# Attention with a gate and a routed feed-forward layer on one core: low parts of the weights moved to VectorE, sorted groups of 7, 9 and 8 tiles between pairs of dense tiles, and new orders of calls

## The chip, the cores and the metric

The kernel runs on one core of one Trainium2 chip. The metric is the device time of one execution in microseconds, as the median of several runs. The engines of a core are TensorE (PE in the profile, PEld its weight loads), VectorE (DVE), ScalarE (ACT), GpSimd (POOL) and SyncE (SP), which here only issues transfers.

## What is computed

The reference, cut to what matters (x is 4 x 1024 x 256, the context 4 x 77 x 256, all float32):

```python
x = x + tanh(g_xattn[0]) * xattn(layernorm(x), ctx, ctx, mask, Wq, Wk, Wv)      # one head, width 256
x = x + tanh(g_ffn[0]) * ffn(layernorm(x), P_w, U1, U2, U3, W1, W2, b2)

def ffn(x, ...):                       # xf is 4096 x 256, 12 experts, 3 chosen of 12
    xa = xf @ P_w.T
    C1, C2, C3 = (top3_softmax(xa @ U.T) for U in (U1, U2, U3))                   # zero off the top 3
    h = gelu(sum(C1[:, e:e+1] * (xf @ W1[e].T) for e in range(12)))
    return sum(C2[:, e:e+1] * (h @ W2[e].T) for e in range(12)) + C3 @ b2
```

## The kernel before, in words

The 4096 rows of x lie in SBUF as 32 tiles of 128 rows (`xb`). Each engine has a block with small functions, one per step, and a long list of calls of them; the list is the order of that engine's queue, and every call waits on counting semaphores for what it needs. An engine never goes past a waiting call. The lists are written out, so the order of the work is the lists and nothing else.

**Groups.** `GROUPS` cuts the tiles into groups, each sorted ("S") or dense ("D"): 2 D, 7 S, 9 S, 2 D, 7 S, 5 D. `STAGES` is the order in which the layers of the sorted groups run, `MEETS` the order of the gathers.

**Attention, per tile.** `xq` (SyncE) loads the turned tile and the mask; `sc` (TensorE) makes scores and router logits; `st` (VectorE) the masked scores and their maximum; `ex`, `zq` (ScalarE) the exponentials and a copy of the logits; `pt`, `pc`, `pv` turn the probabilities and multiply them by the values; `iv`, `x1`, `zc` (VectorE) scale and add. Then `mn`, `xc`, `sq` (ScalarE) centre the row, `tm`, `wt`, `tk` mark its top 3 in each of three routers. `n1` makes the statistics of the first norm and `r1`, `r2` (GpSimd) the inverse roots.

**Routing of a sorted group.** After its last tile: `so1` (VectorE) writes 0/1 choices, `rk` (TensorE) ranks them, `so2` and `so3` (VectorE, lines 875 to 934) place each chosen row into blocks of 128 rows of one expert, `bl`, `cp` hand the expert's column to TensorE, `zr`, `ez`, `so4` make the weights. `X` (GpSimd, line 493) then scatters each tile's rows three times into `sorted_in` in HBM, one indirect transfer per choice, after `cl` (SyncE) has cleared that tensor.

**Pairs.** Two blocks are a pair; a group of n tiles has 16 pairs for 7 and 19 for 9, so 51 pairs in a layer and 102 in all, numbered in the order of `STAGES`. For each: `ld` (SyncE) loads 256 KB, `tb` (TensorE, line 1159) turns it into `turn_ps`, `hi` (ScalarE) rounds it to float32r, `lo` (VectorE, line 1026) makes the rest, `mu` (TensorE, lines 1163 to 1165) multiplies in three passes, `ev` (ScalarE) copies out, `sto` (SyncE) stores 256 KB to `sorted_out`. `tb` of a pair waits for `lo` of the one before. The first `ld` of a group's layer waits for all its scatters.

**Gathers.** `meet` (GpSimd, line 512) gathers a tile's three rows. In layer one ("G") `c1`, `c2`, `ge` sum them with weights and apply gelu, and `Y` (line 521) scatters the result for layer two. In layer two ("F") `fi` (VectorE, line 1045) adds them to `xb`, and `ou` (SyncE) stores the tile. The first gather of a group waits until its last pair is stored.

**Dense tiles.** They take all 12 experts. `dT`, `xh`, `xl` turn and split the tile; `dense("m1", d, p)` multiplies it by two experts (six products of 512 columns, one chunk); `va`, `v1` (line 1065) add with weights; `hs`, `gd`, `hT`, `hh`, `hl` make the hidden row; `dense("m2", d, p)` and `v2` (line 1095), `od` do layer two. A dense tile has 12 chunks and nothing in HBM. Nine tiles are dense: 108 chunks. They stand in TensorE's list between the pairs.

**Bias.** `ct`, `cc`, `bi`, `bb` add the third router's bias for every tile.

**Weights.** `wl` (SyncE) loads two experts (512 KB) into a ring of two stages in `met`, `wh` (ScalarE, line 584) rounds them, and `wb` makes the low part (the rest): low parts 0 to `LOW_ON_POOL` - 1 on GpSimd (line 483), others on VectorE (line 821). Before, `LOW_ON_POOL` is 12, so all are on GpSimd. `wl(c)` waits for the low part c - 2, the dense chunks and the first pair for the low parts they read, and the first gather for the last.

Nothing else plans the order: there is no scheduler at run time.

## Time and profile before

| | us |
|---|---|
| median of the runs (3) | 514.91 (512.88 to 518.12) |
| profiled execution, its own time | 515.93 |
| its span, first to last instruction | 514.0 |
| mean granted TensorE clock | 0.93 of full |
| busy: TensorE / VectorE / GpSimd / ScalarE | 454.9 / 361.1 / 320.2 / 249.1 |
| moved by the queues | 125.08 MB, 243 GB/s |

The times of the steps come from the profiled execution. Its own time is 1.9 us over its span, for what lies before the first and after the last instruction, and 1.0 us over the median. A matmul's end is modelled in the records, so TensorE's busy share is high wherever matmuls follow each other closely.

### The profile page before, as it was taken

The numbers are of one execution on the slowest core, as the hardware profiler recorded it, in microseconds if no ns is written. First come the engines' busy times: TensorE is split into PE (matmuls) and PEld (weight loads), VectorE is DVE, ScalarE is ACT, GpSimd is POOL, SyncE is SP. The second block draws the span as 40 slices with busy tenths as digits, with TensorE's granted clock in tenths as the row PEclk, the third lists the DMA queues.
The fourth block names the chain that finished last, engine by engine and source line by source line (L and its number), as shares of the span: only waits on it lengthen the run. The fifth ranks groups of instructions, "written<-read, shape, count | busy, mean of one in ns | idle before, by whom it ended". The sixth has DMA issues, their size and how long they took to land.

```text
span 514.0 us, 9966 instructions
## 1 busy us (share of the span) xinstructions
PE 454.9 (88%) x2708; PEld 378.4 (74%) x2708; DVE 361.1 (70%) x1248; ACT 249.1 (48%) x646; POOL 320.2 (62%) x332
## 2 busy tenths in 40 slices
PE   5676855898899989999999799999999899899976
PEld 3544633576798877888889788888899788788655
DVE  2888798689967989755565566656557758774786
ACT  1376627554567695536844566535443433422100
POOL 3225457865776587777777777777777557700771
PEclk9957756588999999999999989999999999999998
DMA  6989889666798787877887889787979968952352
GB/s 208 371 259 312 285 286 357 213 190 201 253 303 262 216 266 240 252 252 248 271 275 250 261 273 286 254 250 243 272 248 279 283 203 267 267 174 83 112 137 68
DMA packets 104995, 125.08 MB, mean 243 GB/s; under 512 B 14312, under 2 KB 93040, under 8 KB 104944
## 3 DMA queue, kind: packets, MB, share of 16 engines
q1 hardware_dynamic: 91696, 88.26, 54.1%
q0 software_dynamic: 13248, 36.19, 23.1%
q8 instruction: 26, 0.43, 0.4%
q14 instruction: 25, 0.20, 0.1%
HBM read 62.02 MB, written 62.39 MB: 242 GB/s over the span
## 4 chain that ended last, share of the span: by engine, by line
POOL 28%; PE 25%; DVE 16%; issue 14%; DMA 12%; SPq 2%; ACT 2%; ACTq 0%; DVEq 0%; POOLq 0%
POOL met L512 13%; POOL sorted_in L521 11%; DMA met<-sorted_out,row_at 4%; POOL sorted_in L493 4%; PE prod_ps L1163 3%; PE turn_ps L1159 3%; PE ring_ps L1163 3%; PE att_ps L1243 3%; PE prod_ps L1165 3%; PE prod_ps L1164 3%; PE ring_ps L1164 2%; PE ring_ps L1165 2%; DMA sorted_out<-blocks 2%; PE att_ps L1230 2%; DMA met<-in_w_t 2%
## 5 line engine op out<-in xcount | busy, mean ns | idle before, releaser
L512 POOL DMA_INDIRECT met<-sorted_out,row_at x138 | 135.7, 983 | 82.0 <-issue 74.3
L1163 PE MATMUL prod_ps<-w_hi,block_hi 128*128 x408 | 121.7, 298 | 3.6 <-issue 2.0
L1164 PE MATMUL prod_ps<-w_lo,block_hi 128*128 x408 | 114.5, 281 | 0.0
L1165 PE MATMUL prod_ps<-w_hi,block_lo 128*128 x408 | 114.4, 281 | 0.0
L656 ACT ACTIVATE blocks<-prod_ps 128x512 f32<-128x512 f32 x102 | 60.6, 594 | 74.5 <-PE prod_ps L1165 68.9
L1026 DVE TENSOR_TENSOR block_lo<-turn_ps,block_hi 128x512 fp32r<-128x512 f32 x102 | 70.1, 687 | 32.7 <-ACT block_hi L648 32.4
L648 ACT ACTIVATE block_hi<-turn_ps 128x512 fp32r<-128x512 f32 x102 | 60.7, 596 | 51.6 <-PE turn_ps L1159 49.3
L493 POOL DMA_INDIRECT sorted_in<-xb,row_at x69 | 67.4, 976 | 28.4 <-issue 27.8
L1163 PEld LDWEIGHTS prod_ps<-w_hi,block_hi 128*128 128x128 f32 x408 | 77.1, 189 | 9.6 <-issue 8.2
L521 POOL DMA_INDIRECT sorted_in<-hid,row_at x69 | 68.1, 987 | 22.8 <-issue 20.1
L1164 PEld LDWEIGHTS prod_ps<-w_lo,block_hi 128*128 128x128 f32 x408 | 77.6, 190 | 1.1
L1165 PEld LDWEIGHTS prod_ps<-w_hi,block_lo 128*128 128x128 f32 x408 | 77.1, 189 | 0.0
L1159 PE MATMUL turn_ps<-ident,blocks 128*128 128x128 f32 x408 | 62.6, 276 | 11.8 <-DVE block_lo L1026 11.6
L1159 PEld LDWEIGHTS turn_ps<-ident,blocks 128*128 128x128 f32 x408 | 48.0, 141 | 24.1 <-issue 16.1
L1065 DVE SCALAR_TENSOR_TENSOR dense_work<-ring_ps,comb,dense_work 128x256 f32<-128x256 f32 x90 | 39.2, 476 | 15.2 <-PE ring_ps L1165 14.5
L1163 PE MATMUL ring_ps<-w_hi,x_hi 128*128 128x512 f32 x108 | 49.6, 459 | 0.0
L1163 PE MATMUL ring_ps<-w_hi,h_hi 128*128 128x512 f32 x108 | 46.2, 428 | 3.4 <-DVE h_lo L1077 2.1
L1164 PE MATMUL ring_ps<-w_lo,x_hi 128*128 128x512 f32 x108 | 44.9, 416 | 0.0
L1165 PE MATMUL ring_ps<-w_hi,x_lo 128*128 128x512 f32 x108 | 44.9, 416 | 0.0
L1045 DVE SCALAR_TENSOR_TENSOR xb<-met,scale,xb 128x256 f32<-128x256 f32 x69 | 33.4, 484 | 15.8 <-DMA met<-sorted_out,row_at 13.9
L1165 PE MATMUL ring_ps<-w_hi,h_lo 128*128 128x512 f32 x108 | 43.6, 404 | 0.0
L1164 PE MATMUL ring_ps<-w_lo,h_hi 128*128 128x512 f32 x108 | 43.6, 404 | 0.0
(170 smaller groups left out, 778.5 us busy)
## 6 DMA issues: line engine op xcount, KB each, us to landing
blocks<-sorted_in SPq DMA_DIRECT2D x102, 256.0 KB, 3.9
sorted_out<-blocks SPq DMA_DIRECT2D x102, 256.0 KB
sorted_in<-hid SPq DMA_DIRECT2D x9, 1280.0 KB, 8.2
met<-in_w_t SPq DMA_DIRECT2D x12, 512.0 KB, 4.9
xt<-in_x_turned SPq DMA_DIRECT2D x32, 128.0 KB, 3.1
out<-xb SPq DMA_DIRECT2D x32, 128.0 KB
met<-sorted_out,row_at POOLq DMA_INDIRECT x138
xb<-in_x SPq DMA_DIRECT2D x2, 896.0 KB, 7.4
```

The source lines that it names most:

```text
L493: nc.gpsimd.indirect_dma_start(out=sorted_in[q], in_=xb[:, t, :], in_offset=None, out_offset=bass.IndirectOffsetOnAxis(ap=row_at[:, s, 0, ...
L512: nc.gpsimd.indirect_dma_start(out=met[:, n, r, :], out_offset=None, in_=sorted_out[layer, q], in_offset=bass.IndirectOffsetOnAxis(ap=row_ ...
L521: nc.gpsimd.indirect_dma_start(out=sorted_in[q], in_=hid[:, s % H_RING, :], in_offset=None, out_offset=bass.IndirectOffsetOnAxis(ap=row_at ...
L648: nc.scalar.activation(block_hi[:, k % 2, :, :, :], turn_ps[:, :].rearrange("p (b k t) -> p b k t", b=2, k=KD), ACT.Copy).then_inc(done["h ...
L656: nc.scalar.activation(block_out[:, k % OUT_RING, :, :], prod_ps[:, k % 2, :].rearrange("p (b d) -> p b d", b=2), ACT.Copy).then_inc(done[ ...
L1026: nc.vector.tensor_tensor(block_lo[:, k % 2, :, :, :], turn_ps[:, :].rearrange("p (b k t) -> p b k t", b=2, k=KD), block_hi[:, k % 2, :, : ...
L1045: mm = nc.vector.scalar_tensor_tensor(xb[:, t, :], met[:, use % MET_RING, r, :], scale2[:, s, r:r + 1], xb[:, t, :], ALU.mult, ALU.add)
L1065: mm = nc.vector.scalar_tensor_tensor(acc1[:, e, :], ring_ps[:, bank, e * D:(e + 1) * D], comb1[:, d, 2 * p + e:2 * p + e + 1], acc1[:, e, :],
L1159: return nc.tensor.transpose(dst, src, ident[0:src.shape[0], 0:src.shape[0]])
L1163: nc.tensor.matmul(dst, a_hi[:, k, :], w_hi[:, k, cols], start=k == 0, stop=False)
L1164: nc.tensor.matmul(dst, a_hi[:, k, :], w_lo[:, k, cols], start=False, stop=False)
L1165: mm = nc.tensor.matmul(dst, a_lo[:, k, :], w_hi[:, k, cols], start=False, stop=k == KD - 1)
```

## The change

It does three things.

1. `LOW_ON_POOL` goes from 12 to 0: all twelve low parts of the weights are made on VectorE, by the same subtraction.
2. The groups become 2 D, 7 S, 2 D, 9 S, 2 D, 8 S, 2 D. There are 24 sorted tiles for 23 and 8 dense ones for 9, so 16 + 19 + 18 = 53 pairs per layer and 106 in all, 96 dense chunks for 108, and 240 indirect transfers counted from the first gather on for 228. The sorted groups now hold tiles 2 to 8, 11 to 19 and 22 to 29.
3. Every list of calls is new.

```diff
-GROUPS = (("D", 2), ("S", 7), ("S", 9), ("D", 2), ("S", 7), ("D", 5))
-STAGES = ((0, 1), (0, 2), (0, 4), (1, 1), (1, 2), (1, 4))
+GROUPS = (("D", 2), ("S", 7), ("D", 2), ("S", 9), ("D", 2), ("S", 8), ("D", 2))
+STAGES = ((0, 1), (0, 3), (0, 5), (1, 1), (1, 3), (1, 5))
...
-    LOW_ON_POOL = 12
+    LOW_ON_POOL = 0
...
-            r1(0), r1(1), r1(2), r2(0), wb(0), wb(1), r1(3), r1(4), wb(2), wb(3), r2(1), wb(4), wb(5), X(2)
+            r1(0), r1(1), r2(0), r1(2), r1(3), r2(1), X(2), X(3), X(4), X(5), X(6), X(7), X(8), r2(2), r1(4)
...
-            ou(20), ou(21), ou(22), ou(23), ou(24), ou(30), ou(25), ou(26), ou(31)
+            ld(102), ld(103), sto(98), ou(8), sto(99), sto(100), ld(104), ou(5), ou(0), ou(7), ld(105), sto(101)
+            sto(102), sto(103), sto(104), sto(105), ou(11), ou(2), ou(23), ou(15), ou(25), ou(3), ou(13), ou(20)
+            ou(16), ou(30), ou(14), ou(19), ou(9), ou(4), ou(1), ou(18), ou(17), ou(24), ou(27), ou(22), ou(26)
+            ou(12), ou(6), ou(10), ou(31), ou(21), ou(28), ou(29)
```

Counted in the lists: ahead of the first pair TensorE has 20 attention tiles in both, and 10 dense chunks before, 2 now. From pair 20 to the last pair it has 81 pairs and 70 chunks before, 85 and 66 now, and behind the last pair 20 chunks before, 19 now. In the first stage of layer two it has 6 chunks before and 14 now. Behind the store of the last pair SyncE has 10 output stores before and 28 now. The clearing of the third sorted group (`cl(5, ...)`) stands behind the load of pair 8, that of the third group before (`cl(4, ...)`) ahead of the load of pair 0. Line numbers are one higher in the changed kernel.

VectorE, at the routing of the first sorted group. Before, from the marks of its last tile (`marked`) over the 0/1 choices (`chosen`, so1) to the beginning of so2 (`work<-upto,blocks_of`):

```order
L829 SCALAR_TENSOR_TENSOR scores<-att_ps,rstd,maskb 128x77
L832 TENSOR_REDUCE neg_max<-scores 128x1
L875 TENSOR_SCALAR chosen<-marked 128x168
L850 SCALAR_TENSOR_TENSOR z<-att_ps,inv_sum,zx 128x3x12
L860 MAX top<-z 128x8 x3
L837 RECIPROCAL inv_sum<-row_sum 128x1
L942 TENSOR_TENSOR weight<-z,top 128x252
L947 TENSOR_TENSOR weight<-weight,rstd 128x252
L891 TENSOR_TENSOR work<-misc_ps,steps_of 128x168
L895 TENSOR_REDUCE blocks_of<-work 128x24
L898 TENSOR_TENSOR work<-upto,blocks_of 128x144 x2
L901 TENSOR_REDUCE blocks_to<-work 128x24
```

Now:

```order
L868 MATCH_REPLACE marked<-wanted,z 128x17 x3
L838 RECIPROCAL inv_sum<-row_sum 128x1
L876 TENSOR_SCALAR chosen<-marked 128x168
L822 TENSOR_TENSOR w_lo<-met,w_hi 128x2x512
L838 RECIPROCAL inv_sum<-row_sum 128x1
L843 SCALAR_TENSOR_TENSOR xb,sum<-att_ps,inv_sum,xb 128x256
L892 TENSOR_TENSOR work<-misc_ps,steps_of 128x168
L896 TENSOR_REDUCE blocks_of<-work 128x24
L899 TENSOR_TENSOR work<-upto,blocks_of 128x144 x2
L902 TENSOR_REDUCE blocks_to<-work 128x24
L904 TENSOR_SCALAR passed<-blocks_to,row_no 128x24
```

Between the choices and so2 stood the group's product weights (`weight`) and the router logits of a further tile; now a low part (`w_lo`) and the first product of a further tile stand there, and the group's weights come behind so3.

GpSimd, around the scatters of the first two sorted groups (`sorted_in<-xb`), with the inverse roots (`rstd`) between. Before:

```order
L483 TENSOR_TENSOR w_lo<-met,w_hi 128x2x512 x2
L473 TENSOR_TENSOR var2e<-var,eps 128x7
L476 TENSOR_TENSOR rstd<-var2e,minus_half 128x7
L483 TENSOR_TENSOR w_lo<-met,w_hi 128x2x512 x2
L493 DMA sorted_in<-xb,row_at 4096x256 x21
L483 TENSOR_TENSOR w_lo<-met,w_hi 128x2x512 x2
L473 TENSOR_TENSOR var2e<-var,eps 128x9
L476 TENSOR_TENSOR rstd<-var2e,minus_half 128x9
L462 TENSOR_TENSOR var<-mv,eps 128x5
L465 TENSOR_TENSOR rstd<-var,minus_half 128x5
L483 TENSOR_TENSOR w_lo<-met,w_hi 128x2x512 x3
L493 DMA sorted_in<-xb,row_at 4864x256 x27
```

Now:

```order
L474 TENSOR_TENSOR var2e<-var,eps 128x7
L477 TENSOR_TENSOR rstd<-var2e,minus_half 128x7
L494 DMA sorted_in<-xb,row_at 4096x256 x21
L474 TENSOR_TENSOR var2e<-var,eps 128x2
L477 TENSOR_TENSOR rstd<-var2e,minus_half 128x2
L463 TENSOR_TENSOR var<-mv,eps 128x2
L466 TENSOR_TENSOR rstd<-var,minus_half 128x2
L463 TENSOR_TENSOR var<-mv,eps 128x8
L466 TENSOR_TENSOR rstd<-var,minus_half 128x8
L474 TENSOR_TENSOR var2e<-var,eps 128x9
L477 TENSOR_TENSOR rstd<-var2e,minus_half 128x9
L494 DMA sorted_in<-xb,row_at 4864x256 x27
```

The low parts are gone from between the scatters, and the roots of a two-tile dense group stand there.

TensorE, from the turning of the expert numbers of the first sorted group (`misc_ps<-ident,expert_of`) on. Before, dense chunks (`ring_ps`) stand between the turning of a tile's probabilities and its product with the values (`att_ps<-vbp`):

```order
L1267 MATMUL misc_ps<-ident,expert_of 1x128 x2
L1163 MATMUL ring_ps<-w_hi,x_hi 128x512
L1164 MATMUL ring_ps<-w_lo,x_hi 128x512
L1165 MATMUL ring_ps<-w_hi,x_lo 128x512
L1163 MATMUL ring_ps<-w_hi,x_hi 128x512
L1164 MATMUL ring_ps<-w_lo,x_hi 128x512
L1165 MATMUL ring_ps<-w_hi,x_lo 128x512
L1159 MATMUL att_ps<-ident,probs 77x128
L1163 MATMUL ring_ps<-w_hi,x_hi 128x512
L1164 MATMUL ring_ps<-w_lo,x_hi 128x512
```

Now:

```order
L1268 MATMUL misc_ps<-ident,expert_of 1x128 x2
L1160 MATMUL att_ps<-ident,probs 77x128
L1244 MATMUL att_ps<-vbp,probs_t 128x292
L1160 MATMUL att_ps<-ident,probs 77x128
L1160 MATMUL misc_ps<-ident,work 128x128
L1231 MATMUL att_ps<-qkp,xt 128x113 x2
L1244 MATMUL att_ps<-vbp,probs_t 128x292
L1160 MATMUL att_ps<-ident,probs 77x128
L1244 MATMUL att_ps<-vbp,probs_t 128x292
L1231 MATMUL att_ps<-qkp,xt 128x113 x2
```

Attention products and scores follow each other with no chunk between them.

## Rows read from the trace of the kernel before

**Rows 1.** The page, busy us of each engine, share of the span, instructions.
```profile
PE 454.9 (88%) x2708; PEld 378.4 (74%) x2708; DVE 361.1 (70%) x1248; ACT 249.1 (48%) x646; POOL 320.2 (62%) x332
```

**Rows 2.** Engines by stretch, us from the span's start.
```profile
core 0: us, PE busy (x) PEld busy (x) DVE busy (x) ACT busy (x) POOL busy (x), PEclk, DMA share, GB/s
25.30:73.20 47.90, 32.38 (x119) 22.16 (x120) 39.85 (x220) 28.00 (x104) 20.29 (x15) 0.65 0.88 286
73.20:126.30 53.10, 42.77 (x190) 32.49 (x188) 42.61 (x230) 30.44 (x102) 35.89 (x31) 0.72 0.78 249
126.30:188.80 62.50, 57.92 (x419) 50.88 (x419) 51.65 (x233) 44.33 (x132) 43.89 (x45) 0.98 0.83 257
188.80:472.30 283.50, 271.95 (x1785) 238.18 (x1784) 182.50 (x445) 135.98 (x280) 192.25 (x197) 0.99 0.80 249
472.30:514.00 41.70, 33.90 (x132) 23.88 (x130) 30.07 (x71) 3.70 (x9) 20.85 (x21) 0.96 0.36 104
```

**Rows 3.** Who VectorE waited for, 25 to 188: total us, times, longest.
```profile
DVE xb L842 <- PE att_ps L1243: 6.5, 11, 1.0
DVE inv_sum L837 <- ACT probs L590: 3.4, 5, 1.4
DVE scores L829 <- PE att_ps L1230: 2.8, 3, 2.0
DVE dense_work L1065 <- PE ring_ps L1165: 2.6, 3, 1.6
```

**Rows 4.** Timeline of VectorE: start us, us, line, operation.
```profile
64.84 4.74 DVE L898 TENSOR_TENSOR work<-upto,blocks_of 128x144 f32<-128x144 f32 x2
...
117.98 1.73 DVE L898 TENSOR_TENSOR work<-upto,blocks_of 128x144 f32<-128x144 f32 x2
...
121.09 1.89 DVE L913 TENSOR_SCALAR expert_of<-expert_of 128x2 f32<-128x2 f32 x1
...
162.14 1.74 DVE L942 TENSOR_TENSOR weight<-z,top 128x72 f32<-128x72 f32 x1
...
183.70 0.53 DVE L898 TENSOR_TENSOR work<-upto,blocks_of 128x144 f32<-128x144 f32 x2
```

**Rows 5.** Timeline of GpSimd, the same columns.
```profile
64.70 4.71 POOL L483 TENSOR_TENSOR w_lo<-met,w_hi 128x1024 fp32r<-128x1024 f32 x2 [1.23 <-ACT w_hi L584]
...
120.60 2.36 POOL L483 TENSOR_TENSOR w_lo<-met,w_hi 128x1024 fp32r<-128x1024 f32 x1 [1.27 <-ACT w_hi L584]
...
475.82 0.95 POOL L512 DMA_INDIRECT met<-sorted_out,row_at  x1 [25.74 <-issue]
...
501.64 1.12 POOL L512 DMA_INDIRECT met<-sorted_out,row_at  x1 [0.30 <-issue]
```

**Rows 6.** Groups of VectorE by line and form: busy us, mean ns, idle before.
```profile
L1026 DVE TENSOR_TENSOR block_lo<-turn_ps,block_hi 128x512 fp32r<-128x512 f32 x102 | 70.1, 687 | 32.7 <-ACT block_hi L648 32.4
...
L1065 DVE SCALAR_TENSOR_TENSOR dense_work<-ring_ps,comb,dense_work 128x256 f32<-128x256 f32 x90 | 39.2, 476 | 15.2 <-PE ring_ps L1165 14.5
...
L1045 DVE SCALAR_TENSOR_TENSOR xb<-met,scale,xb 128x256 f32<-128x256 f32 x69 | 33.4, 484 | 15.8 <-DMA met<-sorted_out,row_at 13.9
...
L1072 DVE TENSOR_TENSOR dense_work<-dense_work 128x256 f32<-128x256 f32 x9 | 3.8, 423 | 0.2
```

**Rows 7.** Timeline of TensorE, one pair and one dense chunk.
```profile
450.40 0.60 PE L1159 MATMUL turn_ps<-ident,blocks 128*128 128x128 f32 x4
...
450.75 0.47 PE L1163 MATMUL ring_ps<-w_hi,x_hi 128*128 128x512 f32 x1
...
452.21 0.28 PE L1163 MATMUL prod_ps<-w_hi,block_hi 128*128 x1
...
453.62 0.40 PE L1163 MATMUL ring_ps<-w_hi,h_hi 128*128 128x512 f32 x1
```

**Rows 8.** Who TensorE waited for, 188.8 to 472.3.
```profile
PE turn_ps L1159 <- DVE block_lo L1026: 7.4, 9, 2.6
```

**Rows 9.** Timeline of VectorE, its last instruction.
```profile
511.47 0.42 DVE L1103 TENSOR_TENSOR xb<-xb,dense_work 128x256 f32<-128x256 f32 x1
```

More of the change, by code:

```diff
@@ L1396, in _ @@
-            dense("m2", 7, 2), dense("m1", 8, 3), dense("m2", 7, 3), dense("m1", 8, 4), dense("m2", 7, 4)
-            dense("m1", 8, 5), dense("m2", 7, 5), hT(8), dense("m2", 8, 0), dense("m2", 8, 1), dense("m2", 8, 2)
-            dense("m2", 8, 3), dense("m2", 8, 4), dense("m2", 8, 5)
+            sc(0), vs(), pt(0), vz(), sc(1), pv(0), pt(1), pv(1), sc(2), sc(3), pt(2), pv(2), pt(3), dT(0)
+            pv(3), sc(4), sc(5), pt(4), pv(4), pt(5), pv(5), sc(6), pt(6), sc(7), pv(6), sc(8), pt(7), pv(7)
@@ new lines, in _ @@
+            dense("m1", 1, 5), pt(31), pv(30), dT(9), tb(26), mu(25), pv(31), tb(27), mu(26), bi(9)
+            dense("m2", 0, 5), tb(28), mu(27), tb(29), mu(28), hT(1), tb(30), mu(29), dense("m1", 2, 0), tb(31)
+            mu(30), dense("m2", 1, 0), tb(32), mu(31), dense("m1", 2, 1), tb(33), mu(32), bi(12), tb(34), mu(33)
+            tb(35), dense("m2", 1, 1), mu(34), tb(36), mu(35), dense("m1", 2, 2), tb(37), mu(36)
+            dense("m2", 1, 2), tb(38), dense("m1", 2, 3), mu(37), tb(39), dense("m2", 1, 3), mu(38)
@@ new lines, in _ @@
+            mu(55), dense("m2", 2, 3), tb(57), dense("m1", 3, 4), mu(56), dense("m2", 2, 4), tb(58)
+            dense("m1", 3, 5), mu(57), tb(59), dT(20), dense("m2", 2, 5), mu(58), tb(60), bi(20)
+            dense("m1", 4, 0), mu(59), hT(3), tb(61), mu(60), dense("m2", 3, 0), tb(62), mu(61), bi(13), tb(63)
+            dense("m1", 4, 1), mu(62), dense("m2", 3, 1), tb(64), dense("m1", 4, 2), mu(63), tb(65), mu(64)
+            bi(14), tb(66), mu(65), tb(67), mu(66), dense("m2", 3, 2), tb(68), dense("m1", 4, 3), mu(67)
@@ new lines, in _ @@
+            bi(22), mu(97), bi(23), tb(99), dense("m1", 6, 2), bi(24), mu(98), dense("m2", 5, 2), tb(100)
+            dense("m1", 6, 3), mu(99), tb(101), dense("m2", 5, 3), mu(100), tb(102), dense("m1", 6, 4), bi(25)
+            dense("m2", 5, 4), mu(101), tb(103), mu(102), dense("m1", 6, 5), tb(104), dT(31), mu(103), tb(105)
+            ct(6, 0), mu(104), bi(30), mu(105), bi(31), dense("m2", 5, 5), bi(26), hT(6), dense("m1", 7, 0)
+            bi(27), dense("m2", 6, 0), dense("m1", 7, 1), dense("m2", 6, 1), dense("m1", 7, 2)
@@ L1402 @@
+            dense("m2", 6, 2), dense("m1", 7, 3), dense("m2", 6, 3), bi(28), dense("m1", 7, 4), bi(29)
+            dense("m2", 6, 4), dense("m1", 7, 5), dense("m2", 6, 5), hT(7), dense("m2", 7, 0), dense("m2", 7, 1)
+            dense("m2", 7, 2), dense("m2", 7, 3), dense("m2", 7, 4), dense("m2", 7, 5)
 def kernel(**inputs):
```

334 lines of the change are left out of this document (156 added, 178 removed).

## The prediction

> **What bounds the kernel now.** I read the busy line of the page, then the engines by stretch, the waits of VectorE and of TensorE, and last the timelines of VectorE, GpSimd and TensorE. TensorE is busiest, VectorE second, GpSimd third [rows 1]. The stretches tell more [rows 2]. I cut the span where VectorE ends the routing of the three sorted groups (73.2, 126.3 and about 188), and at the end of the last routed pair's products (472.3).
>
> - 25.3 to 188.8: VectorE is busy 39.85 + 42.61 + 51.65 = 134.1 of 163.5 us, 82%. It carries the attention tiles one after the other. The routing of a sorted group lies behind them in its queue, the scatter calls wait for the routing, the block pairs for the scatters. The 29 us of idle are short waits; the longest sums are those for attention products, exponentials, scores and dense products, together 15.3 us [rows 3]. This stretch is paced by VectorE and the ping-pong with TensorE.
> - 188.8 to 472.3: TensorE is busy 271.95 of 283.5 us, VectorE 182.5, GpSimd 192.3 [rows 2]. TensorE binds, at full clock (0.99).
> - 472.3 to 514.0: 21 gathers of the last sorted group (475.82 to 502.8, one per 1.29 us [rows 5]), the last dense tiles on TensorE and VectorE, and the final sums.
>
> So three terms: start, middle, tail.
>
> **Start (to pair 20, the routing of the third sorted group).** Count VectorE's calls up to the rows of the third sorted group (so3(4) before, so3(5) now), leaving out equal ones.
> Added: 12 low parts of the weights. The trace has no such form on VectorE; 256 elements took 423 ns and 512 took 687 [rows 6], so 264 ns per further 256 give 687 + 2 x 264 = 1.2 us; the pitch of back-to-back calls is nearer 1.15. 12 x 1.15 = +13.8. Bounds: 12 x 1.05 and 12 x 1.25 (two 512s less and with some start).
> Added: the third group now ends at tile 29, not 26, so about two attention tiles more stand ahead. A tile's one call on 256 elements takes 0.48, as those of L1045 do [rows 6]; with its ten smaller calls I take 2.1 us (an estimate), two tiles +4.3 (bounds 2 x 1.0 and 2 x 3.0). Two bias updates and the softmax weights of one more two-tile group: +3.
> Removed: nine dense accumulation calls of two instructions, 476 ns each [rows 6], pitch about 0.85: -7.7; smaller ones and two gathered sums now behind the routing: -2.7.
> Sum +10.7 us of VectorE work.
> Against it stands what the trace shows beside the low parts on GpSimd. Two instructions at L898, which take 0.53 us together at 183.70, took 4.74 at 64.84 and 1.73 at 117.98; an instruction at L913 on two elements took 1.89 at 121.09, and one at L942 on 72 elements 1.74 at 162.14 [rows 4], where 256 elements take 0.42 [rows 6]. GpSimd ran low parts at such moments (64.70 for 4.71, 120.60 for 2.36) [rows 5]. The excess is 4.2 + 1.2 + 1.5 + 1.3 = 8.2 us, each inside or just behind a routing chain. With no low part on GpSimd this goes: -8.2. Net +2.5, and at 82% busy 2.5 / 0.82 = +3.0 us of time.
> This is a rule of the Trainium skill too, GPSIMD Engine Reference, section 1 (Specifications): GpSimd shares its SBUF interfaces with VectorE and contends with VectorE instructions that have two SBUF inputs or use a two-port mode. The trace agrees for L898; the rule also speaks against the change, as each low part on VectorE has two SBUF inputs (rival D).
> Then the idle. The two or three dense chunks in front of an attention product delay it by their own length, and the waits for att_ps (6.5 + 2.8) and ring_ps (2.6) in rows 3 come from that mixture. Before the first pair TensorE now has 2 dense chunks, not 10, and SyncE's queue carries the clearing of the third group (18 pairs x 256 KB = 4.6 MB) and two weight loads behind that point; the queues were 0.88 busy there [rows 2]. VectorE's fillers (top-3 marks, low parts) now stand where it waited for the ranking, as the first order rows show. I take 6 of the 29 us of idle as gone. Start: +3 - 6 = -3 us; bounds +4 (no idle goes, dear low parts) and -10 (the waits of rows 3 go almost wholly).
> GpSimd's own 28 us for low parts are worth nothing by themselves: its scatters wait for VectorE's routing, its first gathers for stored pairs. The first gathers also wait for low part 11, whose load now stands behind the store of pair 12 and whose high part on ScalarE behind tile 29's exponential; I cost that at nothing, since GpSimd has the routing of the third group to wait for anyway; were it late by 5 us beyond that, the middle would lose as much.
>
> **Middle (85 pairs after pair 20, before 81).** A pair costs TensorE 0.35 us for turning (450.40 to 450.75), 1.41 for 12 products (452.21 to 453.62) and about 0.2 of start; a dense chunk 1.46 (450.75 to 452.21) [rows 7]. Pairs: +4 x 1.95 = +7.8. Dense chunks in this stretch: 66, before 70: -4 x 1.43 = -5.7. Two attention tiles and three biases fewer: about -3. Sum -1. TensorE waited 7.4 us in nine places for block_lo [rows 8]; the longest ones fall in the first half of layer two, where 16 pairs had 6 dense chunks between them and now have 14 to 15. I take -3. Middle -4; bounds +3 (the 19 bare pairs are only elsewhere) and -9.
> GpSimd has 240 indirect calls, not 228, +15.5 us at 1.29. It had idle of 25.7 us ahead of 475.82 [rows 5] that covers them; if the third group's scatters start at the same time it now reaches that point about 10 us nearer. Without that cover the 15.5 would come on the path.
>
> **Tail.** The last sorted group has 8 tiles: 24 gathers, +3 x 1.29 = +3.9 on the gather chain, and one more three-step sum (3 x 0.48), while the dense part has 19 chunks, before 20. The gathers were issued by 502.8, with a landing and a sum behind them, and the dense end was at 511.9 [rows 9]; with +5.3 the gather chain comes up level: +1; bounds -1 and +4. 28 output stores now stand behind the last pair's store instead of 10, 18 x 128 KB = 2.4 MB more; the stretch moved 104 GB/s with 0.36 share where others moved 249 to 286 [rows 2], so they hide. Were they not hidden, 2.4 MB at 250 GB/s are 10 us.
>
> **Sum.** -3 - 4 + 1 = -6. The profiled execution took 515.93 us (span 514.0), so 509.9; it lies 1.0 over the median of the runs, so 508.9. Bounds together, unlikely all at one end: -20 to +11.
>
> **Rivals.**
> A, the idle stays: attention's ping-pong with TensorE sets the start, and less work between changes nothing. Start +3, middle -1, tail +1: +3, so 517.9. For it: the exchange has five hand-overs per tile; the four sums of rows 3 are 22 waits, each of 2 us or less. Chance 0.24.
> B, faster by more: the att_ps, ring_ps and x waits of rows 3 go and layer two's bare pairs are filled. Start -10, middle -8, tail 0: -18, so 496.9. Against it: VectorE would have to be 90% busy and more for 160 us. Chance 0.19.
> C, slower, by the clock: in the first two stretches TensorE's granted clock was 0.65 and 0.72, that is, it went between 1.2 and 2.4 GHz, and 0.98 once pairs ran [rows 2]. With eight dense chunks moved out of that time it idles more and may stay at 1.2. Of its 75.2 us busy there ten chunks were some 21 (1.46 / 0.69 each), 54 are attention and routing; all at half clock that is 54 x 0.69 / 0.5 = 74, +20, about half of it on VectorE's waits: start +9, middle -2, tail +1: +8, so 522.9. It decides if VectorE's share falls under about 78%. Chance 0.11.
> The Trainium skill has that rule in TensorE: Matmul & The Clock Gate, What's actually happening: the throttled clock is the default and activity releases it. The stretches agree in kind; how much activity would be missing no row here shows.
> D, slower, by the port: each low part on VectorE waits for a GpSimd call beside it as L898 did, 4.74 / 2 = 2.4 us. Nine of twelve stand beside scatters: about +20, so 529. Against it: the final sums (L1045, two SBUF inputs) ran beside gathers at a mean of 484 ns [rows 6]. Chance 0.04.
>
> **How the numbers follow.** Forecast 508.9 with chance 0.42, its own range 504 to 514. A measurement of this kernel tells about 1% (5 us) from no change. Faster by over 1% is below 509.8: B 0.19 and a good half of the forecast 0.27: 0.46. Slower by over 1% is above 520.1: C, D and a rest of A: 0.16. Within 1%: 0.38. The range of 8 in 10 leaves out half of B and D with half of C: 498 to 522.
>
> **What would show it.** L898 near 0.5 us for two in all three groups; a low part on VectorE at 1.1 to 1.25; so3(5) ended, and pair 20's products, at 184 to 187 (before about 188); from there 279 us to the last pair; GpSimd's first gather of the last group 3.5 us behind that, and 42 to 43 us of tail. VectorE's share under 80% in the start, or a clock under 0.6 in it, would make the start wrong; pair periods over 3.3 us on average, the middle.

## The result, and the profile after

The changed kernel takes 504.46 us (median of 4 runs, 500.47 to 511.98), the kernel before, beside it, 516.06 us. The ratio is 0.975, 95% interval 0.972 to 0.979: 2.5% faster, about 13 us. A second comparison of the same two kernels gave 0.973 (0.969 to 0.977). The forecast was 508.9, a gain of 6. An execution over 1.5% longer than the fastest one of its kernel is slow and left out of the ratios; of the profiled executions two are slow, and the table marks them with a star.

First the page's busy line of the changed kernel, then its engines by stretch. The cuts at 73.2 and 126.3 are at the same times as in [rows 2]; the later ones are at the same events: the last of pair 20's products (183.5, before 188.8), the last of the last pair's (458.0, before 472.3).

```profile
PE 449.0 (89%) x2697; PEld 372.3 (74%) x2697; DVE 356.2 (71%) x1257; ACT 234.5 (47%) x643; POOL 306.5 (61%) x336
```

```profile
core 0: us, PE busy (x) PEld busy (x) DVE busy (x) ACT busy (x) POOL busy (x), PEclk, DMA share, GB/s
25.30:73.20 47.90, 36.27 (x111) 24.34 (x110) 37.13 (x237) 23.68 (x108) 13.87 (x17) 0.50 0.84 262
73.20:126.30 53.10, 44.77 (x246) 34.39 (x245) 47.04 (x241) 34.02 (x117) 25.37 (x26) 0.77 0.83 264
126.30:183.50 57.20, 51.70 (x346) 43.36 (x345) 49.43 (x244) 38.94 (x124) 34.56 (x38) 0.97 0.91 302
183.50:458.00 274.50, 267.01 (x1810) 235.47 (x1809) 172.85 (x406) 128.81 (x271) 201.47 (x207) 1.00 0.83 261
458.00:502.40 44.40, 32.43 (x123) 23.04 (x123) 34.53 (x81) 2.93 (x7) 25.08 (x26) 0.91 0.56 174
```

Three things are to be seen beside [rows 2].

- Start, from 25.3 to pair 20's last product: 158.2 us where 163.5 were. VectorE is busy 37.13 + 47.04 + 49.43 = 133.6 us, before 134.1; its idle time fell from 29.4 to 24.6.
- Middle: 274.5 us for 85 pairs where 283.5 went for 81. TensorE is busy 267.0 (before 272.0) and idle 7.5 (before 11.5).
- TensorE's granted clock is 0.50, that is 1.2 GHz, in the whole first stretch, where it was 0.65: what rival C was afraid of came about, and yet the start is shorter.

Who VectorE waited for in the start, to compare with [rows 3]:

```profile
DVE xb L843 <- PE att_ps L1244: 11.2, 16, 2.1
DVE scores L830 <- PE att_ps L1231: 4.3, 15, 0.7
DVE block_lo L1027 <- ACT block_hi L649: 2.2, 4, 0.9
DVE inv_sum L838 <- ACT probs L591: 0.2, 1, 0.2
```

The waits for attention products and scores grew, from 6.5 + 2.8 to 11.2 + 4.3. Those for exponentials fell from 3.4 to 0.2, and three more waits of the kernel before are gone together with that of L1065 in [rows 3] (kernel before, 25 to 188):

```profile
DVE stats L791 <- DMA xb<-in_x: 2.6, 2, 1.8
DVE xb L1088 <- PE ring_ps L1165: 1.4, 1, 1.4
DVE xb L1095 <- PE ring_ps L1165: 0.7, 2, 0.5
```

So 6.2 us of idle time came and about 10.5 went (3.2 for exponentials, 4.7 for dense products, 2.6 for the loads of x). Of the waits that the prediction named, those for dense products went and those for attention products grew.

The stalls of [rows 4] are gone in all three routings, and the low parts stand on VectorE (timeline of VectorE, changed kernel):

```profile
54.97 1.22 DVE L822 TENSOR_TENSOR w_lo<-met,w_hi 128x1024 fp32r<-128x1024 f32 x1
57.67 0.53 DVE L899 TENSOR_TENSOR work<-upto,blocks_of 128x144 f32<-128x144 f32 x2
...
114.11 0.53 DVE L899 TENSOR_TENSOR work<-upto,blocks_of 128x144 f32<-128x144 f32 x2
116.02 0.17 DVE L914 TENSOR_SCALAR expert_of<-expert_of 128x2 f32<-128x2 f32 x1
...
176.87 0.53 DVE L899 TENSOR_TENSOR work<-upto,blocks_of 128x144 f32<-128x144 f32 x2
```

The group of the twelve low parts, and who TensorE waited for in the middle (for [rows 8]):

```profile
L822 DVE TENSOR_TENSOR w_lo<-met,w_hi 128x1024 fp32r<-128x1024 f32 x12 | 14.6, 1214 | 0.0
```

```profile
PE turn_ps L1160 <- DVE block_lo L1027: 2.1, 2, 1.7
PE prod_ps L1164 <- ACT blocks L657: 1.9, 4, 0.9
PE turn_ps L1160 <- DMA blocks<-sorted_in: 1.4, 2, 1.1
```

1214 ns each, forecast 1.15 to 1.2 us. The wait for `block_lo` fell from 7.4 to 2.1 us; 3.3 us of other waits (for stores and loads of pairs) came in its place.

The tail, ScalarE's last two copies of products and GpSimd's first and last gather of the last group:

```profile
456.14 0.60 ACT L657 ACTIVATE blocks<-prod_ps 128x512 f32<-128x512 f32 x1 [1.36 <-PE prod_ps L1166]
459.48 0.60 ACT L657 ACTIVATE blocks<-prod_ps 128x512 f32<-128x512 f32 x1 [2.74 <-DMA sorted_out<-blocks]
```

```profile
463.61 0.98 POOL L513 DMA_INDIRECT met<-sorted_out,row_at  x1 [3.10 <-issue]
...
492.62 0.95 POOL L513 DMA_INDIRECT met<-sorted_out,row_at  x1 [0.30 <-issue]
```

The last copy waits 2.7 us until an earlier store has left its buffer, so the first gather comes 5.6 us behind the last products (before 3.5). The tail is 44.4 us, before 41.7.

For the experiments, the marks of every profiled execution: first scatter, turning of pair 0, of pair 20 and of the last pair, and the end of the span.

| kernel | scatter | pair 0 | pair 20 | last pair | end | ratio to before (95%) |
|---|---|---|---|---|---|---|
| before | 74.1 | 111.7 | 182.7 | 466.1 | 514.0 | 1 |
| changed | 62.3 | 98.2 | 177.3 | 453.4 | 502.4 | 0.975 (0.972 to 0.979) |
| changed, again * | 61.4 | 96.6 | 175.0 | 457.9 | 506.2 | 0.973 (0.969 to 0.977) |
| before, low parts on VectorE | 70.6 | 115.6 | 187.6 | 474.2 | 522.0 | 1.011 (1.006 to 1.016) |
| changed, low parts on GpSimd | 62.4 | 103.1 | 194.2 | 474.4 | 523.4 | 1.016 (1.012 to 1.020) |
| changed, five of them on GpSimd | 61.4 | 97.2 | 181.7 | 460.8 | 510.3 | 0.989 (0.985 to 0.993) |
| changed, each low part twice | 64.1 | 103.0 | 185.3 | 463.4 | 512.5 | 0.989 (0.985 to 0.993) |
| changed, clock kept up * | 59.3 | 94.0 | 177.6 | 461.1 | 509.9 | 0.975 (0.970 to 0.980) |
| changed, clock and load | 58.9 | 93.8 | 173.4 | 450.1 | 498.8 | 0.982 (0.977 to 0.987) |
| changed, load only | 62.2 | 97.9 | 177.4 | 454.2 | 503.4 | 0.974 (0.970 to 0.979) |
| changed, stores late | 64.0 | 99.5 | 178.3 | 458.1 | 506.6 | 0.980 (0.976 to 0.985) |
| changed, chunks early | 60.6 | 101.6 | 181.4 | 455.4 | 503.7 | 0.989 (0.985 to 0.992) |
| changed, no chunks ahead | 61.2 | 96.8 | 179.8 | 454.8 | 503.4 | 0.987 (0.980 to 0.993) |
| before, chunks late | 72.7 | 106.8 | 185.0 | 468.0 | 515.7 | 1.012 (1.006 to 1.018) |

A mark of one execution is good to some 2 us: the changed kernel and those with an edit further down do the same up to the first scatter, and have it at 60.6 to 64.0. Where a ratio and the span of one profile differ (chunks early), the ratio counts.

### The profile page after: what moved, and what is told of

The parts are those of the page before. It is cut to its first block, busy times and chain, and to the rows that moved or that the text cites. A ratio compares the mean times of both kernels' runs of the same rounds, so it can differ in the third digit from the quotient of the medians.

```text
span 502.4 us, 10001 instructions
## 1 busy us (share of the span) xinstructions
PE 449.0 (89%) x2697; PEld 372.3 (74%) x2697; DVE 356.2 (71%) x1257; ACT 234.5 (47%) x643; POOL 306.5 (61%) x336
## 4 chain that ended last, share of the span: by engine, by line
PE 64%; DMA 13%; DVE 9%; issue 6%; ACT 3%; SPq 2%; POOL 2%; POOLq 0%; ACTq 0%; DVEq 0%
PE prod_ps L1164 9%; PE turn_ps L1160 8%; PE prod_ps L1165 8%; PE prod_ps L1166 8%; PE ring_ps L1164 6%; PE ring_ps L1166 6%; PE ring_ps L1165 6%; DMA sorted_out<-blocks 5%; PE att_ps L1244 5%; PE att_ps L1231 3%; DMA blocks<-sorted_in 3%; DMA met<-sorted_out,row_at 2%; POOL met L513 2%; DMA xb<-in_x 2%; DVE xb L1046 2%
## 5 line engine op out<-in xcount | busy, mean ns | idle before, releaser
L1164 PE MATMUL prod_ps<-w_hi,block_hi 128*128 x424 | 126.0, 297 | 6.7 <-ACT blocks L657 3.9
L1165 PE MATMUL prod_ps<-w_lo,block_hi 128*128 x424 | 118.5, 279 | 0.0
L649 ACT ACTIVATE block_hi<-turn_ps 128x512 fp32r<-128x512 f32 x106 | 63.3, 597 | 93.8 <-PE turn_ps L1160 93.4
L494 POOL DMA_INDIRECT sorted_in<-xb,row_at x72 | 73.9, 1027 | 24.9 <-issue 23.1
L1164 PE MATMUL ring_ps<-w_hi,x_hi 128*128 128x512 f32 x96 | 41.9, 436 | 0.6 <-DVE dense_work L1066 0.6
L1164 PE MATMUL ring_ps<-w_hi,h_hi 128*128 128x512 f32 x96 | 40.6, 423 | 1.9 <-DVE h_lo L1078 1.3
L1244 PE MATMUL att_ps<-vbp,probs_t 77*128 77x292 f32 x64 | 33.5, 618 | 6.2 <-ACT probs_t L605 6.2
L1165 PE MATMUL ring_ps<-w_lo,x_hi 128*128 128x512 f32 x96 | 38.8, 405 | 0.0
L1166 PE MATMUL ring_ps<-w_hi,x_lo 128*128 128x512 f32 x96 | 38.8, 404 | 0.0
L1165 PE MATMUL ring_ps<-w_lo,h_hi 128*128 128x512 f32 x96 | 38.6, 402 | 0.0
L1166 PE MATMUL ring_ps<-w_hi,h_lo 128*128 128x512 f32 x96 | 38.6, 402 | 0.0
```

The source lines that it names most:

```text
L494: nc.gpsimd.indirect_dma_start(out=sorted_in[q], in_=xb[:, t, :], in_offset=None, out_offset=bass.IndirectOffsetOnAxis(ap=row_at[:, s, 0, ...
L649: nc.scalar.activation(block_hi[:, k % 2, :, :, :], turn_ps[:, :].rearrange("p (b k t) -> p b k t", b=2, k=KD), ACT.Copy).then_inc(done["h ...
L1164: nc.tensor.matmul(dst, a_hi[:, k, :], w_hi[:, k, cols], start=k == 0, stop=False)
L1165: nc.tensor.matmul(dst, a_hi[:, k, :], w_lo[:, k, cols], start=False, stop=False)
L1166: mm = nc.tensor.matmul(dst, a_lo[:, k, :], w_hi[:, k, cols], start=False, stop=k == KD - 1)
L1244: nc.tensor.matmul(att_ps[:, t % 2, PV:PV + VP], probs_t[:, :], vbp[:, t // TPB, :], start=True, stop=True).then_inc(done["pv"], 1)
```

## The experiments

**1. The changed kernel again**, as the base for its variants. 

> The changed kernel once more, as the base of its variants on this chip. Both theories: ratio to the kernel before 0.975 (0.971 to 0.979), span of the profiled execution 498 to 504 us.

 Measured: 503.51 us, ratio 0.973. Its profiled execution (starred) took 508.34, and its span of 506.2 lies above the expected 498 to 504. It reached pair 20 at 175.0 but needed 282.9 us from there to the last pair, where the first one needed 276.1. Who TensorE waited for, 183 to 462:

```profile
PE turn_ps L1160 <- DMA blocks<-sorted_in: 5.2, 3, 2.1
```

Loads of pairs came late by 5.2 us in three places, 1.4 in the execution above. So the middle of one execution must not be read to 1 us. Over the profiles without a star, pair 20 to the last pair took 283.0 to 286.6 us (median 283.4) in the three with the old groups, and 274.0 to 280.3 (median 276.7) in the nine with the new ones: about 7 us less. The 9.0 above is one pair of executions, cut at products and not at turnings; by the turnings that pair shows 7.3.

**2. The first part of the change alone.** The kernel before, with its twelve low parts on VectorE, two or three calls behind the point where ScalarE has rounded the weights.

```diff
-    LOW_ON_POOL = 12
+    LOW_ON_POOL = 0
...
-            r1(0), r1(1), r1(2), r2(0), wb(0), wb(1), r1(3), r1(4), wb(2), wb(3), r2(1), wb(4), wb(5), X(2)
+            r1(0), r1(1), r1(2), r2(0), r1(3), r1(4), r2(1), X(2)
...
+            ..., so3(1), wb(4), x1(10), iv(11), so4(1), wb(5), zc(10)
```

> The kernel before with all twelve low parts on VectorE and nothing else changed. Theory 1 (the port: a low part on GpSimd holds up VectorE instructions that read two SBUF operands): L898 takes 0.53 us for two at all three routings, 8.2 us of excess go, 12 x 1.2 = 14 us of work come, net +6 us on a VectorE that is 82% busy: 0 to 7 us slower than before, about 520. Theory 2 (VectorE has time to spare in its waits, the chain goes over its stalls): the work is hidden in waits and the stalls were on the path: 3 to 8 us faster, about 509. Theory 3 (the low parts themselves meet the scatters at the port): low parts beside scatters over 1.5 us each, over 5 us slower.

Measured: 1.1% slower (0.6 to 1.6%), that is 6 us; pair 20 comes 4.9 us later. Timeline of VectorE, first and second routing:

```profile
65.61 0.53 DVE L898 TENSOR_TENSOR work<-upto,blocks_of 128x144 f32<-128x144 f32 x2
69.66 1.22 DVE L821 TENSOR_TENSOR w_lo<-met,w_hi 128x1024 fp32r<-128x1024 f32 x1
...
123.94 0.53 DVE L898 TENSOR_TENSOR work<-upto,blocks_of 128x144 f32<-128x144 f32 x2
125.85 0.17 DVE L913 TENSOR_SCALAR expert_of<-expert_of 128x2 f32<-128x2 f32 x1
```

The stalls are gone here too (0.53 where 4.74 and 1.73 stood, 0.17 where 1.89), with groups and order unchanged. 14.6 us of work came. The stalls that went sum to 8.7 us against the usual times of the same instructions (the prediction had 8.2, with 1.5 for L913 and 1.3 for L942, where the traces give 1.7 and 1.5). The net is +5.9, measured 5 to 6. Theory 1 holds. The run shows the sum only; what the work and the stalls are worth each is not shown. It also says that the first part of the change is a loss when taken alone; groups and order together have to earn about 19 us, not 13. No run has the new groups with the old order, so how the 19 divide between them is open.

**3. The reverse: the changed kernel with the low parts back on GpSimd.**

```diff
-    LOW_ON_POOL = 0
+    LOW_ON_POOL = 12
...
-            r1(0), r1(1), r2(0), r1(2), r1(3), r2(1), X(2), X(3), X(4), X(5), X(6), X(7), X(8), r2(2), r1(4)
+            r1(0), r1(1), r2(0), r1(2), r1(3), r2(1), wb(0), X(2), X(3), wb(1), X(4), X(5), wb(2), wb(3), X(6)
+            X(7), wb(4), X(8), wb(5), r2(2), wb(6), r1(4)
```

> The changed kernel with all twelve low parts back on GpSimd, five of them between the scatters of the first sorted group. Theory 1: VectorE loses 14 us of work, but stalls beside the low parts come back (3 to 8 us, where a call with two SBUF operands meets one), and each low part between the scatters delays the first pair by 2.4 us: pair 0 about 8 us later, then some of it caught up; 3 to 8 us slower than the changed kernel, about 510. Theory 2 (what moved the low parts is worth nothing, groups and order made the gain): within 2 us of the changed kernel. Theory 3 (the low parts burden VectorE): 3 to 6 us faster than the changed kernel.

Measured: 523.86 us, 1.6% slower than the kernel before and some 20 us slower than the changed one. No theory had that size. Timeline of GpSimd, and two of VectorE's waits up to 190:

```profile
92.21 2.37 POOL L484 TENSOR_TENSOR w_lo<-met,w_hi 128x1024 fp32r<-128x1024 f32 x1
...
98.27 2.40 POOL L484 TENSOR_TENSOR w_lo<-met,w_hi 128x1024 fp32r<-128x1024 f32 x1
```

```profile
DVE block_lo L1028 <- ACT block_hi L650: 7.4, 6, 3.4
DVE weight L949 <- POOL rstd L477: 6.2, 1, 6.2
```

Two causes act together. The stalls are back: six VectorE instructions last 1.78 to 2.99 us where they take 0.18 to 0.49 otherwise, 12.2 us too long in all. Three of them:

```profile
69.61 2.99 DVE L1016 TENSOR_TENSOR work<-c,work 128x84 fp32r<-128x84 f32 x1
...
143.26 2.86 DVE L987 SCALAR_TENSOR_TENSOR scale<-share,tg,zinv 128x27 f32<-128x27 f32 x1
...
178.59 2.37 DVE L1001 SCALAR_TENSOR_TENSOR comb<-weight,tg,zinv 128x24 f32<-128x24 f32 x1
```

So the 14.6 us of work taken off VectorE are nearly all lost again: up to pair 20's products it is busy 132.3 us, in the changed kernel 133.6. And GpSimd's queue is longer: low parts stand between the scatters of the first group, pair 0 is 5 to 6 us late, and the second group's scatters and the inverse roots (`rstd`), for which VectorE waits 6.2 us, stand behind further low parts. VectorE's idle time in the start rises from 24.6 to 42.5 us. How much of that rise comes from the queue, and how much from stalls that hold up the other engines in turn, no run separates. This holds for this placement of the calls; another one was tried next.

**4. Five low parts on GpSimd, only where its queue stood idle** (5, 6 and 7 between the first two groups' scatters, 10 and 11 behind the second's). `low_part` then counts the calls of the engine in question.

```diff
-    LOW_ON_POOL = 0
+    LOW_ON_POOL = (5, 6, 7, 10, 11)
...
+            ..., X(8), wb(5), r2(2), wb(6), r1(4), r1(5), wb(7), r2(3), X(11), ..., X(19), wb(10), r2(4), r1(6)
+            wb(11), meet("G", 2)
```

> The changed kernel with low parts 5, 6, 7, 10 and 11 on GpSimd in the two stretches in which it has nothing to do (between the scatters of the first and the second group, and behind those of the second), the other seven on VectorE. Theory 1 (VectorE paces the start, and a low part costs GpSimd nothing where its queue stands idle): 5 x 1.2 = 6 us less on VectorE, about 2 us of it given back where one meets an instruction with two SBUF operands: 2 to 5 us faster than the changed kernel. Theory 2 (any low part on GpSimd costs, as with all twelve there): slower than the changed kernel by 2 us and more. Theory 3: within 1.5 us.

Measured: 1.4 to 1.6% slower than the changed kernel, so theory 2. Both of its causes stand in the timelines; GpSimd first, then VectorE:

```profile
92.25 2.40 POOL L488 TENSOR_TENSOR w_lo<-met,w_hi 128x1024 fp32r<-128x1024 f32 x1 [2.61 <-ACT w_hi L590]
...
99.88 2.48 POOL L488 TENSOR_TENSOR w_lo<-met,w_hi 128x1024 fp32r<-128x1024 f32 x1 [4.28 <-ACT w_hi L590]
...
165.85 2.41 POOL L488 TENSOR_TENSOR w_lo<-met,w_hi 128x1024 fp32r<-128x1024 f32 x1 [0.64 <-ACT w_hi L590]
```

```profile
95.64 0.23 DVE L953 TENSOR_TENSOR weight<-weight,rstd 128x72 f32<-128x72 f32 x1 [4.14 <-POOL rstd L481]
...
100.63 1.77 DVE L1003 SCALAR_TENSOR_TENSOR comb<-weight,zinv 128x24 f32<-128x24 f32 x1
...
102.33 0.23 DVE L1005 SCALAR_TENSOR_TENSOR comb<-weight,tg,zinv 128x24 f32<-128x24 f32 x1
...
115.96 1.98 DVE L909 TENSOR_SCALAR passed<-blocks_to,row_no 128x24 f32<-128x24 f32 x1
...
165.92 2.37 DVE L1005 SCALAR_TENSOR_TENSOR comb<-weight,tg,zinv 128x24 f32<-128x24 f32 x1
```

VectorE waits 4.1 us for roots that stand behind low part 5, and three small instructions beside low parts 6, 7 and 11 take 1.8 to 2.4 us: L1005 took 0.23 at 102.33 and 2.37 at 165.92. A fourth, beside low part 10, took 0.95 for 0.42; the stalls sum to 6.1 us. 6 us of work were saved and 10 came. An idle queue is not idle when what stands behind the new call is waited for elsewhere.

**5. The price of VectorE's work in the start.** Each low part computed twice.

```diff
+                step(nc.vector.tensor_tensor(lo, wstage[:, c % W_RING, :, :], hi.bitcast(F32), ALU.subtract))
+                dve.wait_ge(dve_step, made[0])
                 nc.vector.tensor_tensor(lo, wstage[:, c % W_RING, :, :], hi.bitcast(F32), ALU.subtract
                                         ).then_inc(done["wbV"], 1)
```

> The changed kernel with each low part computed twice on VectorE, 12 x 1.2 = 14.5 us more of the work whose price the prediction took at 1/0.82 of its length. Theory 1 (VectorE paces the start): pair 20 comes 12 to 17 us later, the kernel 10 to 17 us slower than the changed kernel. Theory 2 (the low parts stand where VectorE waits, mostly hidden): 3 to 8 us slower.

Measured: 1.4 to 1.6% slower than the changed kernel, 7 to 8 us for 14.6 us of work. Pair 20 is 8 to 10 us later. The time lies in theory 2's range, and pair 20 below theory 1's. It is about half of the work. VectorE is busy 147.8 us up to pair 20's products, 14.2 more than in the changed kernel, and its idle time falls from 24.6 to 18.8. The prediction priced an added us on VectorE at 1/0.82 us; at these places the waits take up about half of it.

**6. The clock (rival C).** Six idle products of 128 columns per attention tile on TensorE, written to a part of `prod_ps` that nobody reads.

```diff
+            def spin(n):
+                for k in range(n):
+                    nc.tensor.matmul(prod_ps[:, 1, 0:P], ident[:, :], ident[:, :], start=True, stop=True)
...
             def pt(t):
+                spin(4 if 1 <= t < 20 else 0)
...
             def pv(t):
+                spin(2 if 1 <= t < 20 else 0)
```

> The changed kernel with six idle 128-column products on TensorE per attention tile, for tiles 1 to 19, written where nobody reads. Theory 1 (the clock of 0.50 up to the first pair costs time, through the attention products for which VectorE waits 11.2 us): granted clock over 0.8 from 30 us on, the waits of L843 for att_ps halved, 4 to 6 us faster than the changed kernel, about 499. Theory 2 (VectorE's own work paces the start): the clock rises, the time stays within 1.5 us. Theory 3: the clock stays at 0.50 and the products only delay: 2 to 8 us slower.

Measured: ratio 0.975, the same as the changed kernel. The engines by stretch:

```profile
25.30:73.20 47.90, 40.21 (x282) 35.23 (x281) 39.36 (x246) 25.78 (x116) 16.28 (x19) 0.95 0.87 269
73.20:126.30 53.10, 45.40 (x307) 39.75 (x306) 44.10 (x230) 31.82 (x109) 22.94 (x24) 0.90 0.80 259
```

The clock went from 0.50 to 0.95 and from 0.77 to 0.90; VectorE's wait for scores fell from 4.3 to 1.1 us and that for attention products from 11.2 to 8.0, not by half; the first scatter came 2 to 3 us earlier. Its wait for `block_hi` rose from 2.2 to 9.4 us. Theory 1's gain of 4 to 6 us did not come. Then the scores of tile 20 waited for their mask, whose load SyncE issues behind that of pair 0 (TensorE, same kernel):

```profile
94.05 0.66 PE L1160 MATMUL turn_ps<-ident,blocks 128*128 128x128 f32 x4 [1.66 <-DMA blocks<-sorted_in]
96.48 0.77 PE L1231 MATMUL att_ps<-qkp,xt 128*128 128x113 f32 x2 [1.78 <-DMA maskb<-in_mask]
```

**7 and 8. That load moved ahead**, alone and together with the idle products.

```diff
-            xq(18), cl(3, 3), wl(5), xq(19), wl(6), ld(0), xq(20), ld(1), xq(21), ld(2), xq(22), ld(3), ld(4)
+            xq(18), cl(3, 3), wl(5), xq(19), wl(6), xq(20), ld(0), ld(1), xq(21), ld(2), xq(22), ld(3), ld(4)
```

> The changed kernel with the load of tile 20 (turned tile and mask) ahead of the load of pair 0 on SyncE. Theory 1: scores of tile 20 wait 0.7 us less, pair 0 is loaded at the same time: 0 to 1 us faster. Theory 2: nothing changes.

> Both: idle products that keep the clock up, and the load of tile 20 ahead of the load of pair 0. Theory 1 (the 2 us that the higher clock gained up to the first scatters were lost again in the wait of tile 20's scores for their mask, 1.8 us): pair 0's products 2 to 3 us earlier than in the changed kernel, and the kernel 1.5 to 3 us faster than it. Theory 2 (VectorE paces the start whatever the clock): within 1 us of the changed kernel.

Measured: alone 0.974, no difference. Together, one profiled execution was the fastest of its runs (500.97) with pair 20 at 173.4, 2 to 4 us earlier than in the changed kernel; but its six runs have a median of 505.85 and a ratio of 0.982, no better than the changed kernel's and perhaps 3 to 5 us worse. Theory 1 falls: the higher clock together with the idle products that make it brings no gain that these runs can tell. What the clock would bring without the added products is not shown; they keep TensorE busy for 40.21 us of the first stretch where it was 36.27. Why six runs do not show what one profile does is open.

**9. The tail's stores.** No output store ahead of the last pair's store, and tile 22's first behind it.

```diff
-            ld(102), ld(103), sto(98), ou(8), sto(99), sto(100), ld(104), ou(5), ou(0), ou(7), ld(105), sto(101)
-            sto(102), sto(103), sto(104), sto(105), ou(11), ou(2), ...
+            ld(102), ld(103), sto(98), sto(99), sto(100), ld(104), ld(105), sto(101)
+            sto(102), sto(103), sto(104), sto(105), ou(22), ou(8), ou(5), ou(0), ou(7), ou(11), ou(2), ...
```

> The changed kernel with no output store ahead of the last pair's store, and the store of tile 22 first behind it, so that no output store starts until the gathers of the last group run. Theory 1 (output stores beside the last pair stores held those up: the store of pair 103 took 5.4 us to land and the copy of pair 105's products waited 2.7 us for it): first gather of the last group 3.5 us behind the last products, not 5.6, and 1.5 to 2 us faster. Theory 2 (gathers and queues are the cause, not the output stores): within 0.7 us. Theory 3: the stores now come too late at the end: 1 to 3 us slower.

Measured: 0.980 (0.976 to 0.985), not faster, perhaps 2 to 4 us slower. The first gather came 4.6 us behind the last products; in the unedited kernel's second profile it was 4.5 too. A copy of one of the last two pairs' products still waited 2.5 us for an earlier store, with no output store ahead of the last pair's. Theory 1 falls.

**10. Four more chunks ahead of pair 0** in the changed kernel, with their additions on VectorE. Of the five that the edit moves up, `dense("m1", 0, 1)` stood ahead of pair 0 already, so six stand there now and not two.

```diff
+            ..., pt(14), dense("m1", 0, 1), pv(13), pv(14), sc(15), sc(16), bl(1), pt(15), dense("m1", 0, 2)
+            pv(15), pt(16), dense("m1", 0, 3), ..., pt(18), dense("m1", 0, 4), ..., ct(1, 3)
+            dense("m1", 0, 5), tb(0)
```

> The changed kernel with its dense chunks m1(0, 1) to m1(0, 5) between the attention tiles 14 to 19, ahead of pair 0 (six chunks there instead of two), with their VectorE additions. Theory 1 (prediction's: chunks in front of attention products make the waits of L843 and L830 long, and taking them away gave the idle back): pair 0 comes 3 to 5 us later, pair 20 1 to 3 us later, the kernel 1 to 3 us slower than the changed kernel. Theory 2 (the chunks fall in waits and lift the clock above 0.50): within 1 us or up to 2 us faster.

Measured: 0.989, that is 1.3 to 1.6% slower than the changed kernel, 7 to 8 us. First scatter to pair 0 takes 41.0 us, where it takes 35.2 to 35.9; pair 20 is 4 to 6 us late. The direction is theory 1's and the size more than it said, but its waits explain little: those for attention products and scores sum to 16.7 us, in the changed kernel to 15.5, while VectorE's idle time in the start rose from 24.6 to 28.9.

**11. The mirror in the kernel before: chunks moved behind pair 0**, to pairs 0 to 6. Seven are moved; four of them stood among the ten ahead of pair 0's turning, so six are left there, not five.

```diff
+            ..., tb(1), mu(0), dense("m1", 1, 0), rk(2), tb(2), mu(1), dense("m2", 0, 0), pv(19), sc(20), tb(3)
+            mu(2), dense("m1", 1, 1), bi(3), tb(4), mu(3), dense("m2", 0, 1), ...
```

> The kernel before with its dense chunks m1(1, 0) to m1(1, 3) and m2(0, 0) to m2(0, 2) moved behind pairs 0 to 6, so that five chunks stand ahead of pair 0 instead of ten; groups, low parts and all else as before. Theory 1 (the order alone gives part of the gain: a chunk ahead of pair 0 holds up the attention products on which VectorE and pair 0 hang, as five of them cost the changed kernel some 7 us): pair 0 is 3 to 6 us earlier, pair 20 2 to 5 us earlier, 2 to 5 us faster than the kernel before. Theory 2 (the effect belongs to the new groups and lists alone, the chunks only change places): within 1.5 us or slower.

Measured: 1.2% slower (0.6 to 1.8%). First scatter to pair 0 is 3.5 us shorter, as theory 1 says, but pair 0 to pair 20 takes 78.2 us and not 71.0: what is gained ahead of pair 0 (3.5 us) is paid twice behind it (7.2). Theory 2.

**12. The last two chunks of the changed kernel moved behind pair 0 as well**, with the load of tile 20 ahead.

```diff
+            ..., tb(1), mu(0), dense("m1", 0, 0), ct(2, 0), tb(2), pv(19), mu(1), tb(3), mu(2), dense("m1", 0, 1)
```

> The changed kernel with the two dense chunks that were left ahead of pair 0 behind pairs 0 and 2, and the load of tile 20 ahead of the load of pair 0. Theory 1: two chunks less ahead of pair 0, at the clock of 0.50 each 2.6 us of TensorE, give 1 to 3 us; faster than the changed kernel by 1 to 2 us, ratio to before near 0.97. Theory 2 (they stood in waits): within 1 us of the changed kernel.

Measured: 0.987, 1.2 to 1.4% slower than the changed kernel. Pair 0 to pair 20 takes 83.0 us where it takes 78.4 to 79.5. Neither theory foresaw a loss. VectorE's waits for attention products fell from 11.2 to 8.1 us, as fewer chunks in front of them would have it, but those for `block_hi` rose from 2.2 to 7.7. No variant is measurably faster than the changed kernel.

## Why the prediction was right, and where it was not

The time lies in the range (498 to 522), and "faster" was the likeliest sign. It also lies in the forecast's own range (504 to 514), but by 0.5 us only, and the second comparison (503.51) lies below it. The size was off by half: -6 forecast, -13 measured. In the first pair of profiles the start gave -5.3 (forecast -3), the middle -9.0 (-4) and the tail +2.7 (+1). So the signs of the three terms were right. Two counts of work were mis-sized, and the reason given for the idle time was in the main wrong.

- **Price of a low part on VectorE:** 1.2 us, measured 1.214. Right.
- **Stalls beside GpSimd's low parts, 8.2 us:** right that they go, and shown: such stalls are there in the four kernels of the table that have low parts on GpSimd, and in none of the ten others. Measured they sum to 8.7. Experiment 2 gives the price of the whole step, +5.9 by these two terms, 5 to 6 measured.
- **VectorE's work in the start, +2.5 net:** measured -0.5 busy (134.1 to 133.6). The sum of the terms was 3 us too dear; that is more than the whole miss of the start (2.3 us). Low parts and stalls are measured, so it lies in the other calls added and taken out, -3.1 by the forecast and about -6.4 by difference; which of them was not measured.
- **1/0.82 of time per us of work:** not borne out. Experiment 5 shows about a half in the new lists; experiment 2 fits the full length in the old ones.
- **Idle, -6 of 29 us:** -4.8 measured, so the size was near, by luck in the main. The waits for `att_ps`, to be shortened by the missing chunks, grew by 6.2 us; those for exponentials, dense products and loads of x went. Experiments 10, 11 and 12 show that the number of chunks ahead of pair 0 is not the lever by itself: four more, four fewer and two fewer each cost 1.2 to 1.6%. What the new lists did to the idle time is a matter of all their places together; no run traces it to one.
- **GpSimd's 28 us for low parts, "worth nothing by themselves":** this fits the old lists, where the scatters wait for VectorE and moving the low parts cost 5 to 6 us. It is wrong for the new ones. There the first scatter starts 12 us earlier, and putting the low parts back costs 20 us as placed in experiment 3, or 7 to 8 for five of them (experiment 4). The forecast added up three parts of a change that was made as one, so no term of its sum holds this.
- **Middle, -4:** about -7 over the profiles without a star, -9.0 in the first pair. The direction was right. Of the first pair, TensorE's idle time gave -4.0 (forecast -3; the waits for `block_lo` alone fell by 5.3, and loads and stores of pairs took 3.3 back) and its busy time -4.9, where the count of pairs and chunks said -1. From start to start of its instructions, without the idle time, the chunks gave -5.5 (forecast -5.7) and the attention -3.8 (about -3 with the biases), but the four more pairs only +4.2, not +7.8: a pair took 1.93 us before and 1.88 now, over 85 pairs. Why it got shorter, no run shows.
- **Tail, +1:** +2.7 in one pair; from the last pair's turning to the end 47.7 to 47.9 us in three profiles with the old groups, 48.3 to 49.5 in eleven with the new, so +1. Right.
- **The signs named beforehand:** L898 and the time of a low part came as said. The others missed: pair 20's products at 183.5 (184 to 187), 274.5 us from there (279), the first gather 5.6 us behind (3.5), a tail of 44.4 (42 to 43). The clock under 0.6, which was to make the start wrong, came, with the start shorter all the same; VectorE's share was 84%.
- **Rival A** (idle stays) is out. **Rival B** (-18) had the sign and overshot by 5; of the waits that it wanted gone, those for `ring_ps` and the first loads of x went and those for `att_ps` grew. **Rival C**: its condition came true (clock 0.50), its consequence did not. **Rival D** was right that low parts on VectorE and scatter calls meet, and had the one that waits wrong, as follows.

## What to carry to other kernels

Price a move of work between engines together with the reordering that it makes possible: here the same move was a loss of 6 us in the old order, and undoing it in the new one cost 20 us, or 7 to 8 for five of the twelve, as they were placed. In a start that several engines pace hand in hand, an earlier first pair or fewer chunks ahead of it prove nothing; read the mark at which the next bound takes over (pair 20), and be ready for both directions of a shift to cost, as they did here. Before filling an idle stretch of GpSimd with arithmetic, look at what stands behind it in the queue and which VectorE instructions run beside it.
